# Wide cross attention: a slot's products regrouped on TensorE, and the order of ScalarE and VectorE with them

### What is the reference?

```python
def _L3_xattn_ref(q_in, k_in, v_in, key_mask, Wq, bq, Wk, bk, Wv, bv, Wo, bo):
    HEADS, QSIZE, KSIZE = (16, 64, 64)
    qw = (q_in @ Wq + bq).reshape(B, M, HEADS, QSIZE)
    kw = (k_in @ Wk + bk).reshape(B, N, HEADS, QSIZE)
    vw = (v_in @ Wv + bv).reshape(B, N, HEADS, KSIZE)
    a = jnp.einsum('bmhd,bnhd->bhmn', qw, kw) / jnp.sqrt(jnp.float32(QSIZE))
    a = jnp.where(key_mask[:, None, None, :], a, -jnp.inf)
    a = jax.nn.softmax(a, axis=-1)
    o = jnp.einsum('bhmn,bnhd->bmhd', a, vw).reshape(B, M, HEADS * KSIZE)
    return o @ Wo + bo
```

### What does the change do?

On TensorE, a slot's products come in this order after the change: scores of pair u, the output projection of a finished batch where there is one, the weighing of pair u-2, then the full-array products and turnings: keys of u+2, first head's turning, queries of u+2, second head's turning, values of u+2. On ScalarE and VectorE the copies and the softmax steps are put in a matching order. No instruction is added or taken away, and buffers and semaphores are as before.

```diff
--- before.py
+++ after.py
@@ -2304,7 +2304,14 @@
 
             free = None
             for u in a.slots:
-                n = u + a.AHEAD
+                n, p = u + a.AHEAD, u - 2
+                if a.is_pair(u):
+                    pe.wait_ge(a.taken_k, u + 1)
+                    pe.wait_ge(a.taken_q, u + 1)
+                    for t in range(QT):
+                        if u > 0:
+                            pe.wait_ge(a.topped, 4 * (u - 1) + 2 * (t + 1))
+                        scores(u, t)
                 b, c = a.where(u - 3)
                 if a.is_pair(u - 3) and c == CH - 1:
                     pe.wait_ge(*free)
@@ -2315,36 +2322,6 @@
                                              w["wo"][:, i * C:(i + 1) * C], start=i == 0, stop=i == CH - 1)
                     last.then_inc(a.projected, 1)
                     free = (a.added, b + 1)
-                if a.is_pair(n):
-                    b, c = a.where(n)
-                    if free is not None:
-                        pe.wait_ge(*free)
-                    pe.matmul(G[:, :], w["wk"][:, c * P:(c + 1) * P], m.ctxT[:, b * SK:(b + 1) * SK], start=True,
-                              stop=True).then_inc(a.made_k, 1)
-                if a.is_pair(u):
-                    pe.wait_ge(a.taken_k, u + 1)
-                    pe.wait_ge(a.taken_q, u + 1)
-                    for t in range(QT):
-                        if u > 0:
-                            pe.wait_ge(a.topped, 4 * (u - 1) + 2 * (t + 1))
-                        scores(u, t)
-                if a.is_pair(n):
-                    pe.wait_ge(a.taken_k, n + 1)
-                    pe.matmul(G[:, 0:S], w["wq"][:, c * P:(c + 1) * P], m.hT[:, b * S:(b + 1) * S], start=True,
-                              stop=True).then_inc(a.made_q, 1)
-                if a.is_pair(u - 1):
-                    turn(u - 1, 0)
-                if a.is_pair(n):
-                    pe.wait_ge(a.taken_q, n + 1)
-                    for t in range(KT):
-                        at = b * SK + t * P
-                        last = pe.matmul(G[:, t * P:(t + 1) * P], m.ctxT[:, at:at + P], w["wv"][:, c * P:(c + 1) * P],
-                                         start=True, stop=True)
-                    last.then_inc(a.made_v, 1)
-                    free = (a.taken_v, n + 1)
-                if a.is_pair(u - 1):
-                    turn(u - 1, 1)
-                p = u - 2
                 if a.is_pair(p):
                     pe.wait_ge(a.low_copied, 2 * (p + 1))
                     pe.wait_ge(a.high_copied, 2 * (p + 1))
@@ -2357,6 +2334,28 @@
                             last = pe.matmul(m.pO[at:at + WIDE, 0:S], m.v[:, p % 5, t, at:at + WIDE], probT(p, h)[:, t, :],
                                              start=t == 0, stop=t == KT - 1)
                     last.then_inc(a.weighed, 1)
+                if a.is_pair(n):
+                    b, c = a.where(n)
+                    if free is not None:
+                        pe.wait_ge(*free)
+                    pe.matmul(G[:, :], w["wk"][:, c * P:(c + 1) * P], m.ctxT[:, b * SK:(b + 1) * SK], start=True,
+                              stop=True).then_inc(a.made_k, 1)
+                if a.is_pair(u - 1):
+                    turn(u - 1, 0)
+                if a.is_pair(n):
+                    pe.wait_ge(a.taken_k, n + 1)
+                    pe.matmul(G[:, 0:S], w["wq"][:, c * P:(c + 1) * P], m.hT[:, b * S:(b + 1) * S], start=True,
+                              stop=True).then_inc(a.made_q, 1)
+                if a.is_pair(u - 1):
+                    turn(u - 1, 1)
+                if a.is_pair(n):
+                    pe.wait_ge(a.taken_q, n + 1)
+                    for t in range(KT):
+                        at = b * SK + t * P
+                        last = pe.matmul(G[:, t * P:(t + 1) * P], m.ctxT[:, at:at + P], w["wv"][:, c * P:(c + 1) * P],
+                                         start=True, stop=True)
+                    last.then_inc(a.made_v, 1)
+                    free = (a.taken_v, n + 1)
 
         @ph.block.scalar
         def _(act):
@@ -2372,7 +2371,20 @@
                 act.activation(probT(u, h)[:, 0:2, :], turned_half(0), ACT.Copy).then_inc(a.low_copied, 1)
 
             for u in a.slots:
-                n = u + a.AHEAD
+                n, p = u + a.AHEAD, u - 2
+                if a.is_pair(u):
+                    for h in range(2):
+                        exponential(u, h, 0)
+                    exponential(u, 0, 1)
+                if a.is_pair(p):
+                    b, c = a.where(p)
+                    act.wait_ge(a.weighed, p + 1)
+                    if b >= 2:
+                        act.wait_ge(a.projected, b - 1)
+                    act.activation(m.oT[:, b % 2, c, :], m.pO[:, 0:S], ACT.Identity,
+                                   bias=w["bv"][:, c:c + 1]).then_inc(a.weighed_out, 1)
+                if a.is_pair(u):
+                    exponential(u, 1, 1)
                 if a.is_pair(n):
                     _, c = a.where(n)
                     act.wait_ge(a.made_k, n + 1)
@@ -2380,31 +2392,15 @@
                         act.wait_ge(a.scored, 2 * (n - 2))
                     act.activation(m.kT[:, n % 3, :], G[:, :], ACT.Identity,
                                    bias=w["bk"][:, c:c + 1]).then_inc(a.taken_k, 1)
-                if a.is_pair(u):
+                if a.is_pair(u - 1):
                     for h in range(2):
-                        exponential(u, h, 0)
-                if a.is_pair(u - 1):
-                    take_low(u - 1, 0)
+                        take_low(u - 1, h)
                 if a.is_pair(n):
                     act.wait_ge(a.made_v, n + 1)
                     if n >= 5:
                         act.wait_ge(a.weighed, n - 4)
                     act.activation(m.v[:, n % 5, :, :], G[:, :].rearrange("p (t c) -> p t c", c=P),
                                    ACT.Copy).then_inc(a.taken_v, 1)
-                if a.is_pair(u):
-                    exponential(u, 0, 1)
-                if a.is_pair(u - 1):
-                    take_low(u - 1, 1)
-                if a.is_pair(u):
-                    exponential(u, 1, 1)
-                p = u - 2
-                if a.is_pair(p):
-                    b, c = a.where(p)
-                    act.wait_ge(a.weighed, p + 1)
-                    if b >= 2:
-                        act.wait_ge(a.projected, b - 1)
-                    act.activation(m.oT[:, b % 2, c, :], m.pO[:, 0:S], ACT.Identity,
-                                   bias=w["bv"][:, c:c + 1]).then_inc(a.weighed_out, 1)
 
         @ph.block.vector
         def _(dve):
@@ -2428,6 +2424,10 @@
 
             for u in a.slots:
                 n = u + a.AHEAD
+                if a.is_pair(u):
+                    for t in range(QT):
+                        for h in range(2):
+                            maximum(u, h, t)
                 b, c = a.where(u - 3)
                 if a.is_pair(u - 3) and c == CH - 1:
                     dve.wait_ge(a.projected, b + 1)
@@ -2437,7 +2437,10 @@
                                       ALU.add).then_inc(a.added, 1)
                 if a.is_pair(u):
                     for h in range(2):
-                        maximum(u, h, 0)
+                        dve.wait_ge(a.exped, 4 * u + 3 + h)
+                        dve.reciprocal(m.inverse[:, u % 2, h, :], m.total[:, u % 2, h, :]).then_inc(a.inverted, 1)
+                if a.is_pair(u - 1):
+                    take_high(u - 1, 0)
                 if a.is_pair(n):
                     _, c = a.where(n)
                     dve.wait_ge(a.made_q, n + 1)
@@ -2446,16 +2449,7 @@
                     dve.tensor_scalar(m.qT[:, n % 3, :], G[:, 0:S], w["bq"][:, c:c + 1], 1.0 / float(WIDE) ** 0.5,
                                       ALU.add, ALU.mult).then_inc(a.taken_q, 1)
                 if a.is_pair(u - 1):
-                    take_high(u - 1, 0)
-                if a.is_pair(u):
-                    for h in range(2):
-                        maximum(u, h, 1)
-                if a.is_pair(u - 1):
                     take_high(u - 1, 1)
-                if a.is_pair(u):
-                    for h in range(2):
-                        dve.wait_ge(a.exped, 4 * u + 3 + h)
-                        dve.reciprocal(m.inverse[:, u % 2, h, :], m.total[:, u % 2, h, :]).then_inc(a.inverted, 1)
 
 
 def conv_phase(nc, m, w):
```

### What does the profiler show before the change?

How to read it: one execution, slowest core, us unless ns; L and a number is a source line. 1 busy time by engine, 2 the same in 40 slices (tenths; PEclk the granted TensorE clock), 3 DMA queues, 4 the chain that set the end, 5 groups by cost and what they waited for, 6 DMA issues and landing times. The chain is left out here.

```text
span 2714.7 us, 41908 instructions
## 1 busy us (share of the span) xinstructions
PE 2029.2 (75%) x14328; PEld 1260.0 (46%) x14329; DVE 1503.1 (55%) x3591; ACT 1222.1 (45%) x2855; POOL 1092.5 (40%) x1086
## 2 busy tenths in 40 slices
PE   3882578757765698769549966589999999649837
PEld 1442355524553233347337744346666666425425
DVE  5666765466645678444465453445555555467533
ACT  1562366426652367523214422256666666414412
POOL 2320676047720343143100024256766767425222
PEclk7896799878987699879769877789999999869959
DMA  5630000020000523011110012210000000023102
GB/s 143 83 37 6 1 1 1 1 95 1 1 1 8 115 44 50 2 48 55 52 53 1 1 49 61 62 68 1 1 1 1 1 1 1 1 32 48 20 24 61
DMA packets 80028, 83.71 MB, mean 31 GB/s; under 512 B 13984, under 2 KB 75168, under 8 KB 78784
## 3 DMA queue, kind: packets, MB, share of 16 engines
q1 hardware_dynamic: 67568, 59.82, 11.1%
q0 software_dynamic: 10528, 20.44, 2.3%
q10 hardware_dynamic: 1728, 0.79, 0.2%
HBM read 42.39 MB, written 19.05 MB: 23 GB/s over the span
## 5 line engine op out<-in xcount | busy, mean ns | idle before, releaser
L2280 POOL TENSOR_SCALAR L3x_prob<-L3x_prob,L3x_inverse 128x512 f32<-128x512 f32 x256 | 395.8, 1565 | 182.9 <-DVE L3x_inverse L2458 182.9
L2420 DVE CUSTOM_DVE_ANT_0 L3x_prob<-L3x_pS,L3x_mask_now 128x512 f32<-128x512 f32 x256 | 166.0, 686 | 147.4 <-PE L3x_pS L2288 147.4
L2365 ACT ACTIVATE L3x_prob<-L3x_prob,L3x_row_top 128x512 f32<-128x512 f32 x256 | 183.0, 715 | 73.0 <-DVE L3x_row_top L2420 73.0
L922 DVE TENSOR_REDUCE L1x_row_top<-L1x_pS 128x2 f32<-128x1024 f32 x128 | 155.2, 1223 | 57.7 <-PE L1x_pS L737 57.0
L866 ACT ACTIVATE L1x_prob_by_key<-L1x_pX 128x512 f32<-128x512 f32 x256 | 146.1, 597 | 85.9 <-PE L1x_pX L744 82.0
L2301 PE MATMUL L3x_pT<-const,L3x_prob 128*128 128x128 f32 x1024 | 136.7, 277 | 10.9 <-POOL L3x_prob L2280 10.9
L1804 ACT ACTIVATE L0f_prob<-L0f_prob,L0f_row_top 128x128 f32<-128x128 f32 (+1 forms) x256 | 106.5, 422 | 50.8 <-DVE L0f_row_top L1863 50.6
L2288 PE MATMUL L3x_pS<-L3x_kT,L3x_qT 64*128 64x512 f32 x512 | 128.5, 620 | 0.0
L2301 PEld LDWEIGHTS L3x_pT<-const,L3x_prob 128*128 128x128 f32 x1024 | 115.1, 141 | 25.2 <-POOL L3x_prob L2280 14.8
L2357 PE MATMUL L3x_pO<-L3x_probT,L3x_v 128*64 128x256 f32 x1024 | 125.7, 388 | 0.7 <-ACT L3x_o_turned L2406 0.7
L2427 DVE COPY L3x_probT<-L3x_pT 128x512 f32<-128x512 f32 x128 | 88.5, 692 | 39.1 <-PE L3x_pT L2301 38.9
(11 more groups left out here) (504 smaller groups left out, 5310.6 us busy)
## 6 DMA issues: line engine op xcount, KB each, us to landing
L0x_key_stack<-xw SPq DMA_DIRECT2D x48, 128.0 KB
L1x_key_stack<-xw SPq DMA_DIRECT2D x96, 64.0 KB
L3f_stacks<-L3f_qk_part SPq DMA_DIRECT2D x96, 64.0 KB
fw<-in_f_L3f SPq DMA_DIRECT2D x1, 4483.5 KB, 13.5
fw<-in_f_L1f POOLq DMA_DIRECT2D x1, 4359.0 KB
fw<-in_f_L0f POOLq DMA_DIRECT2D x1, 3890.0 KB
fw<-in_f_L2f SPq DMA_DIRECT2D x1, 3460.0 KB, 11.9
L0x_query_stack<-xw SPq DMA_DIRECT2D x42, 64.0 KB
```

What stands on the lines that cost most here:

```text
L922: dve.tensor_reduce(m.top[:, g % 3, at:at + 2], m.pS[:, j % 2, :].rearrange("p (t k) -> p t k", k=SK), AX_X, ALU.max, negate=True).then_in ...
L2280: pool.tensor_scalar(prob(u, h, t), prob(u, h, t), m.inverse[:, u % 2, h, t:t + 1], None, ALU.mult).then_inc(a.normed, 1)
L2365: act.activation(prob(u, h, t), prob(u, h, t), ACT.Exp, scale=-1.0, bias=m.top[:, u % 2, h, t:t + 1], accum_out=m.total[:, u % 2, h, t:t + ...
L2420: dve.tensor_tensor_reduce(prob(u, h, t), m.pS[:, 2 * t + h, :], m.mask_now[:, b % 2, :], -1.0, 3.0e38, ALU.add, ALU.min, accum_out=m.top[ ...
```

### How long did it take before?

| | before |
|---|---|
| median of 3 runs | 2725.44 us |
| lowest, highest | 2718.52, 2729.93 us |
| profiled execution | 2716.45 us |
| its span | 2714.7 us |
| TensorE matmul busy in the span | 2029.2 us (75%) |
| mean granted TensorE clock | 0.869 |
| slots in the changed phase | 64, of about 8 to 13 us each |

### What was expected?

The prediction took TensorE to bound the phase, with the query product then waiting for ScalarE's key copy. Ordinary slots +18 us and projection slots -8 us summed to +10 us, 2735 us, range 2712 to 2751.

### Faster or slower?

Faster: a run takes 0.57% less time than it did.

| | before | after |
|---|---|---|
| median, all runs beside each other | 2723.10 us (6 runs) | 2707.73 us (6 runs) |
| lowest to highest | 2718.52 to 2729.93 us | 2703.09 to 2712.81 us |
| span of the profiled execution | 2714.7 us | 2705.6 us |
| changed phase, start of the first to start of the last instruction on the shared bank | 593.0 us | 578.6 us |

The ratio is 0.9943, with a 95% interval of 0.9924 to 0.9962: the kernel became 15 us (0.57%) faster. The forecast was 2735 us. The phase in the two traces differs by 14.4 us, nearly the whole of it. The spans differ by 9 only, because the unchanged stages behind the phase, which take 357 to 362 us from trace to trace of the kernels shown here, fell 5 us longer in the trace of after.

The account below looks back on a forecast made before the run.

Parts of the forecast that it names:

- The forecast sum, +10 us: Whole kernel: +18 us from fifty-six ordinary slots, -8 us from eight projection slots, giving 2735 us.
- An ordinary slot lasts 8.12 us: Steady stretch before the change: one ordinary slot, from scores to scores, read as 8.12 us.
- TensorE bounds the phase: Steady stretch before the change: TensorE, busy 392.9 of 400 us at full clock, sets the phase's time.
- The 7.1 us without work: TensorE's time not busy in the steady 400 us, read as belonging to six projections, 1.2 us each.
- The query product starts at 6.0 us and the slot becomes 8.45 us: Ordinary slot after: query product waits for ScalarE's later key copy, TensorE ready at about 5.7; slot 0.33 us longer.
- The eight projection slots save about 1 us each: Projection slots: the moved projection has its two waits covered, -8 us in all.
- The change of array shape is worth 0.2 us at most: TensorE, each of 64 slots: one of four changes between half-array and full-array products saved, at most 0.2 us.
- a way to the other side: If ScalarE delivers keys by 5.7 us: 13 us plus projections' 8 saved, 2704 us; chance 0.17 of over 0.5% faster.

Follow-up runs that it names:

- the old order with two small moves: Kernel before, with the first head's reciprocal ahead of the second high copy and the projection behind the scores: 2711.40 us, ratio 0.9955.

### Why was the prediction wrong?

The kernel was forecast 10 us slower, at 2735 us, and became 15 us faster, 2708 us against 2723. The main cause is not that products of one array shape stand together. It is that three waits went: those around the output projection (9.3 us in the seven intervals of the trace that hold one), a loop through GpSimd that drew out the end of the phase (4.8 us), and a late start of the first scores (2.8 us). Ordinary slots became slower, by 0.06 us each, which comes to 2.4 us net in the 56 intervals without a projection, since the intervals at both ends of the phase gave 1.0 us back. The sum of these is -14.5 us; the phase shrank by 14.4. Each of the three was undone by itself in the changed kernel, and the phase grew by 6.0, 5.0 and about 2.6 us.

The forecast sum, +10 us, and this one lie 25 us apart. About 9.5 us of that come from a query product forecast 0.17 us too late in 56 slots, 6.2 from a slot of before that was taken 0.11 us too short, 7.5 from the two ends of the phase, and 1.3 from the projections.

**"An ordinary slot lasts 8.12 us" and "TensorE bounds the phase": wrong, and here the mechanism failed.** The slot that was read stands behind a projection, where GpSimd had caught up. The usual slot before the change was 8.23 us, held by a loop: 6.18 us of scaling on GpSimd, then turning, copy and reciprocal, 2.04 us, before the next scaling. With only the first reciprocal put ahead of that copy in the kernel before, every ordinary slot fell to 8.12 us and the kernel took 2711.6 us, ratio 0.9971. So the comparison began 0.11 us too low. That TensorE's matmuls were busy in 392.9 of 400 us hid it: with the shorter slots the same stretch shows 392.9 us again. The 7.1 us without work were, as the forecast read them, the two waits of six projections.

**"The query product starts at 6.0 us and the slot becomes 8.45 us": right in mechanism, too large.** The query product did wait for the key copy on ScalarE, 0.27 us in each slot, but it started at 5.82 us and the slot was 8.28. The sum had added full durations, and the instruction behind the output copy starts 0.36 us after it, not 0.45. The Trainium skill, page "ScalarE: Activation LUTs", section "What ACT_TABLE_LOAD costs", says that activations back to back overlap by about 93 ns; this trace agrees with its 0.09 us. The rest is a key copy of 0.67 us in place of 0.69, and 0.05 us from its end to the query product in place of 0.1. With the key copy put ahead of the output copy the slot fell to 8.16 us and the kernel to 2701.2 us, ratio 0.9927, which shows the wait to be real. Against a usual slot of 8.23 us, 8.29 is 0.06 us longer, where 0.33 was forecast.

**"The eight projection slots save about 1 us each": right, somewhat small.** Each interval with a projection went from 13.28 to 11.96 us, 1.32 us. There were seven such intervals; the eighth projection ends the phase. With the projection alone put back to the head of its slot, the interval was 12.82 us and the phase 6.0 us longer, at 2714.7 us, ratio 0.9981. Of the 9.3 us that is 6; in that kernel only one of the two waits returns, 0.69 us, because scores and not keys stand behind the projection. Moving the projection alone in the kernel before won 0.74 us per slot, because the value product then waited 0.58 us for the query copy; the kernel took 2717.4 us, ratio 0.9989, no gain clear of the interval.

**"The change of array shape is worth 0.2 us at most": right as a bound, and far above the measured price.** No row of the kernel before gave the 0.2. One more entry into half-array work per slot made the slot 0.05 us longer, 8.21 against 8.16, and the entry by itself shows as 0.09 us. The Trainium skill, page "TensorEngine Tiling (Array Packing)", section "Key Properties", says that changing the tiling mode drains TensorE; here that is 3 us net in 64 slots, and only the entry from full-array work shows a price. The regrouped order with the key copy early, 8.16 us, is no shorter than the old order with its loop opened, 8.12, and the old order with two small moves took 2711.4 us, ratio 0.9955, not to be told from the change's 0.9943.

**What the prediction left out: both ends of the phase.** It multiplied one slot by 64. The first scores now come ahead of the third key product, 13.1 us after the phase's first product in place of 15.85. At the end TensorE has no products of a next pair to fill in with, and before the change it waited up to 1.99 us at a time for GpSimd, whose reciprocals stood behind copies that waited for the turning of the pair before. With only the reciprocals put back there in the changed kernel, the end grew from 19.1 to 23.5 us and the kernel took 2714.4 us, ratio 0.9969. In the kernel before, one reciprocal moved by itself had won nothing at the end (23.9 us), so the gain there needs the new order of the products as well. In the waits the granted clock fell, and a weighing of 1.95 us took 3.03 before the change and 3.68 with the reciprocals put back; both times TensorE had to wait for GpSimd again behind it (1.09 and 0.72 us), so these slow weighings are not what made the end long.

**Luck.** The forecast named a way to the other side, 2704 us, near the measured 2708. It had 13 us from 64 slots shorter by 0.2 us each; but the ordinary slot became longer, 8.29 us in place of 8.23, and the gain came from elsewhere.

What stays open: the start of the phase was sized by a run whose granted clock differed (2.55 us after a comparison at like clock); the end differs by 1.6 us between two traces of the same program there, by the clock; what holds the slot at 8.16 us once the key copy is early; and whether the kernel with the key copy early beats the changed one by more than the runs scatter.

### What carries over to other kernels?

Read several slots before taking one as the usual one, and follow each engine's program once around: an instruction that stands behind a copy of the stage before can tie two slots into a loop, although no engine of it is busy all the time and TensorE looks full. Price the fill and the drain of a pipeline beside its steady slot; here both ends gave 7.5 of 14.4 us. A product that shares a bank with others goes where something else on the same engine covers both its waits.

### What did the runs show of the hardware?

TensorE went from half-array scores to half-array weighing in the same 1.92 us as to a full-array product; the change that showed a price is from a full-array product into half-array work, 1.06 us from the key product to weighing against 0.97 from the key product to turning. TensorE's busy time did not show waits of 0.1 us: 392.93 of 400 us stood in the row both with slots of 8.23 us and with slots of 8.12.

At the end of the phase the granted clock, 1.00 (2.4 GHz) until then, fell in all five traces in which TensorE waited 1.99 us at a time, to between 0.50 (1.2 GHz) and 0.71 in the lowest stretch of 5 us. Of seven traces with waits of at most 0.93 us it stayed at 1.00 up to the projection in six and fell to 0.67 in one. What it cost depends on what stood behind: a weighing of 3.03 us before the change, and one of 3.68 with the reciprocals put back, were followed by another wait for GpSimd, while with the projection alone moved the next scores stood behind a weighing of 2.63 us, and that interval took 9.79 us in place of 8.22.
